# Four graph layers with residual norms on eight cores: full-height bias products, epsilon inside the statistics, a finer last half, new orders

## The chip, the cores and the metric

One Trainium2 chip, all eight cores. Sixteen graphs of 512 nodes are spread over the cores, two for each, called graph 0 and graph 1. No core talks to another. The metric is the device time in microseconds of the slowest core, as a median over runs.

## What is computed

Each layer's result is added to its input and normalised over the 128 features (mean and variance, epsilon 1e-5). Cut to what matters:

```python
def _layernorm(x, axis=-1, eps=1e-05):
    m = jnp.mean(x, axis=axis, keepdims=True); v = jnp.var(x, axis=axis, keepdims=True)
    return (x - m) / jnp.sqrt(v + eps)

# layer 0: 1x1 convolution, 17-tap convolution, distance-weighted messages, a GRU
s = x @ w_se.T + b_se
A = exp(-|s_i - s_j|^2) * mask
msg = relu(x @ w_msg.T + b_msg);  x_nmp = A @ msg
h = relu(bn1(conv1(x)));  x_conv = relu(bn2(conv2(h)) + x)
# gates r, z and the new state from [x_conv, x_nmp] and x; result (1 - z) * n + z * x
# layer 1: q, k, X = leaky_relu(x W); A = adj * sigmoid(q k / sqrt(128)), scaled by
#          d^-1/2 on both sides, d = row sums of A; result A_norm @ X
# layer 2: logmap0(x), product with adj, expmap0 and projection (norms, tanh, log)
# layer 3: A_hat = adj + I, scaled by its degrees; relu(A_norm @ (x W.T + b)) * mask
x = _layernorm(x + layer(x, ...))      # four times
```

## The kernel before

All data of a core stays on the chip once loaded. Every engine has one queue of small named steps, written out by hand as a list; a step waits on semaphores and raises others. The order of the lists is the schedule: nothing passes a waiting step on its own engine.

**TensorE.** `kept_warm(n)` issues n products of ones whose result nobody reads. `messages(g, half)` and `message_bias(g)` make x W_msg plus its bias; `first_conv(g, half)` the 1x1 convolution; `factors(g)` the projection for the distances, its bias as the last product of the group. Most products of layer 0 are triple (leading part by leading part, leading by rest, rest by leading), issued by `product` (L1182) and `taps` (L1188). The 17 taps are split into `sum_taps`, `even_taps` and `odd_taps`, three products a tap. Then `distances`, `summed_messages`, the gates (`..._of_state`, `..._of_messages`, `..._of_conv`), the transposes `state_by_nodes` and `first_norm_by_features`, `linear`, `queries`, `keys`, `attention`, `attention_degree` (products by a column of ones, L1394), `attended`, `supports` (both in `chunk_rows`, L1206), `last_aggregation` (L1417 to L1421) and `last_linear` (L1428). Two of the bias products have a stationary or moving operand of two rows only: `SE_BIAS` by `ONER[0:2, :]` (L1225), and `ONER[0:2, 0:P]` by `MSG_BIAS` (L1236); both biases lie in `BIAS_SPLIT`, a leading and a rest row.

**ScalarE** makes leading parts (copies to the product format), all functions (relu, exp, sigmoid, tanh, log), and reads PSUM: `leading_x`, `first_conv` (L510, L511), `leading_sum_weights`, `exps`, `sigmoids`, `support_norms`, `second_norm`, `third_norm`, `last_sums` (L601), `last_linear` (L607).

**VectorE** makes the rests (`rest_of_x`, `rest_of_h1`, `rest_of_sum`, ...), masks by the adjacency (`masked_weights` L815, `masked_attention` L867), residuals and statistics. A norm is `norm_stats` (L759, six numbers a chunk of 128 nodes) and `norm_moments`: an aggregation (L766) for each of two chunks, a wait for them, and an addition of epsilon (L769). The tangent map of layer 2 is a chain of two-column steps: `tangent_factor` (L918 to L928), `tangent_series` (L935 to L943), `tangent` (L950 to L956).

**GpSimd** takes the powers -1/2 and 1/2 (`rstd` L386, `deviation_and_rstd` L391, `attention_power` L418, `norm_power`, `degree_power`), and some large additions: `attention_sum` (L370), `own_loops` (L412, the identity added to the adjacency's diagonal blocks), two of `masked_weights`, `plain_weights`, `kept_state`.

**SyncE** issues all loads, in the order first weights, x of graph 0 in two halves, x of graph 1, biases, odd and even weights, adjacency, gates and the rest, and then four stores of half a graph (L296). `rstd(3, g, half)`, `output(g, half)` and `store(g, half)` close the kernel in halves of two chunks.

## Time and profile before

| | us |
|---|---|
| median of 3 runs | 113.91 |
| lowest and highest | 112.28, 114.07 |
| the profiled execution, its own time | 113.68 |
| its span on the slowest core | 111.3 |
| spans of its eight cores | 109.4 to 111.3 |

The time of an execution is longer than the longest span, by 2.4 us here: the span runs from the first to the last instruction of a core. Engines are PE (TensorE's products), PEld (its weight loads), DVE (VectorE), ACT (ScalarE), POOL (GpSimd) and SP (SyncE). The page gives the busy share of each; the view of cores gives span and mean granted clock of TensorE, as a share of 2.4 GHz.

### The profile page before, as it was taken

How to read it: one execution, taken by the hardware profiler on the slowest of the kernel's cores; microseconds unless marked ns; L12 is line 12 of the kernel's file. 1: busy time of each engine (PE TensorE's matmuls, PEld its weight loads, DVE VectorE, ACT ScalarE, POOL GpSimd, SP SyncE). 2: the span in 40 equal slices, each digit the busy share in tenths (PEclk: the TensorE clock that was granted, in tenths of full speed). 3: DMA queues.
4: the chain of work that ended last, by engine and by line, in shares of the span. 5: the costliest groups of instructions: out<-in, count | busy, mean ns of one | idle time of the engine just before them, and what ended most of it. 6: DMA issues, size and time to landing. Idle time of an engine off the chain costs nothing.

```text
span 111.2 us, 1863 instructions; the slowest of 8 cores (109.4 to 111.3 us)
## 1 busy us (share of the span) xinstructions
PE 99.2 (89%) x570; PEld 78.9 (71%) x570; DVE 81.9 (74%) x298; ACT 55.4 (50%) x121; POOL 46.9 (42%) x78
## 2 busy tenths in 40 slices
PE   5979999999999999999999998999999299899700
PEld 4866699997797865887446543997899099788500
DVE  3347799999984005687789705898899997799881
ACT  4148997089019161347647655501306715768610
POOL 5600000001990053008422876578128878760540
PEclk9999999999999999999999999999999967999975
DMA  3599999400000000000000000000000000000033
GB/s 92 70 309 290 288 340 295 152 0 0 3 0 0 6 0 0 0 0 0 3 0 0 0 0 6 0 3 0 0 9 0 0 0 0 0 0 3 0 94 94
DMA packets 3741, 5.72 MB, mean 51 GB/s; under 512 B 274, under 2 KB 1812, under 8 KB 3732
## 3 DMA queue, kind: packets, MB, share of 16 engines
q1 hardware_dynamic: 3732, 5.61, 17.3%
q8 instruction: 4, 0.07, 0.2%
q14 instruction: 5, 0.04, 0.1%
HBM read 5.09 MB, written 0.52 MB: 50 GB/s over the span
## 4 chain that ended last, share of the span: by engine, by line
PE 56%; DVE 19%; POOL 10%; issue 5%; DMA 4%; ACT 2%; POOLq 1%; SPq 1%; DVEq 0%; ACTq 0%
PE PS_CONV L1188 12%; PE PS_D L1182 10%; POOL LATE L370 7%; PE PS_D L1283 6%; PE PS_K L1188 5%; DMA X_IN<-in_xT 4%; PE PS_CONV L1206 3%; PE PS_K L1182 3%; PE PS_D L1206 2%; PE PS_D L1394 2%; PE PS_K L1417 2%; PE PS_D L1251 2%; DVE ST L759 2%; DVE A L867 2%; POOL D L418 2%
## 5 line engine op out<-in xcount | busy, mean ns | idle before, releaser
L386 POOL TENSOR_TENSOR SD<-MV,POW 128x2 f32<-128x2 f32 x12 | 8.5, 708 | 17.8 <-DVE MV L769 17.8
L375 POOL TENSOR_TENSOR WL<-LATE,WH 128x1152 fp32r<-128x1152 f32 x1 | 2.7, 2653 | 21.5 <-ACT WH L493 21.5
L1188 PE MATMUL PS_CONV<-H1H,WH 128*128 128x256 f32 x36 | 11.3, 314 | 0.0
L1188 PE MATMUL PS_CONV<-H1L,WH 128*128 128x256 f32 x36 | 10.1, 281 | 0.0
L1188 PE MATMUL PS_CONV<-H1H,WL 128*128 128x256 f32 x36 | 10.1, 280 | 0.0
L1195 PE MATMUL PS_D<-ONER 128*128 128x512 f32 x24 | 7.9, 474 | 1.4 <-POOL ONER L323 1.4
L1283 PE MATMUL PS_D<-A,MSG 128*128 128x512 f32 x16 | 7.7, 592 | 0.0
L1188 PEld LDWEIGHTS PS_CONV<-H1L,WH 128*128 128x128 f32 x36 | 6.8, 189 | 0.9 <-issue 0.7
L1188 PEld LDWEIGHTS PS_CONV<-H1H,WH 128*128 128x128 f32 x36 | 6.8, 188 | 0.9 <-issue 0.7
L815 DVE TENSOR_TENSOR A<-A,ADJ 128x512 f32<-128x512 f32 x6 | 7.2, 1258 | 0.0
L1195 PEld LDWEIGHTS PS_D<-ONER 128*128 128x128 f32 x24 | 5.2, 233 | 2.4 <-POOL ONER L323 1.4
L1206 PE MATMUL PS_CONV<-FX,ADJ 128*128 128x129 f32 x32 | 4.9, 318 | 2.1 <-DVE FX L956 2.1
L1188 PEld LDWEIGHTS PS_CONV<-H1H,WL 128*128 128x128 f32 x36 | 6.8, 189 | 0.0
L391 POOL TENSOR_TENSOR SD<-MV,POW 128x4 f32<-128x4 f32 x4 | 4.2, 1060 | 5.2 <-DVE MV L769 5.2
L1206 PEld LDWEIGHTS PS_CONV<-FX,ADJ 128*128 128x128 f32 x32 | 4.6, 226 | 2.5 <-issue 2.5
L867 DVE TENSOR_TENSOR A<-A,ADJ 128x512 f32<-128x512 f32 x8 | 6.2, 804 | 0.2 <-ACT A L567 0.2
L515 ACT ACTIVATE A<-PS_D 128x512 f32<-128x512 f32 x8 | 4.3, 604 | 3.6 <-PE PS_D L1251 3.6
L841 DVE SCALAR_TENSOR_TENSOR GT<-PS_D,FIRST,R 128x512 f32<-128x512 f32 x2 | 1.5, 750 | 6.1 <-ACT R L533 6.1
L586 ACT ACTIVATE T<-T,MINUS 128x2 f32<-128x2 f32 x4 | 1.2, 294 | 9.0 <-DVE T L928 9.0
L362 POOL TENSOR_TENSOR X_IN<-LATE,X_IN 128x512 f32<-128x512 f32 x2 | 2.6, 1294 | 6.8 <-ACT LATE L542 6.8
L1206 PEld LDWEIGHTS PS_K<-LATE,A 128*128 128x128 f32 x32 | 3.8, 191 | 1.9 <-DVE LATE L887 1.9
L572 ACT ACTIVATE LATE<-LATE,SHIFT,SD 128x128 f32<-128x128 f32 x8 | 3.5, 485 | 3.2 <-DVE SHIFT L910 3.2
(239 smaller groups left out, 314.4 us busy)
## 6 DMA issues: line engine op xcount, KB each, us to landing
ADJ<-in_adjT SPq DMA_DIRECT2D x2, 1024.0 KB, 12.6
LATE<-in_even SPq DMA_DIRECT2D x1, 576.0 KB, 8.0
LATE<-in_gates SPq DMA_DIRECT2D x1, 576.0 KB, 12.0
LATE<-in_odd SPq DMA_DIRECT2D x2, 256.0 KB, 5.9
out<-OUT SPq DMA_DIRECT2D x4, 128.0 KB, 2.0
X_IN<-in_xT SPq DMA_DIRECT2D x2, 128.0 KB, 3.7
X_IN<-in_xT SPq DMA_DIRECT2D x1, 256.0 KB, 5.4
WF<-in_plain SPq DMA_DIRECT2D x1, 256.0 KB, 13.3
```

Of the source, the lines that this page charges most:

```text
L370: Q.tensor_tensor(ASUM[g], A1[g][:, 0, :] if c == 1 else ASUM[g], A1[g][:, c, :], ALU.add).then_inc(ev["asum_ready"], 1)
L386: Q.tensor_tensor(SD[g][:, layer, 1, of_half(half)], MV[g][:, layer, 2, of_half(half)], POW[:, 1, 0:2], ALU.pow).then_inc(ev[f"ln{layer}_r ...
L391: Q.tensor_tensor(SD[g][:, layer, :, of_half(half)], MV[g][:, layer, 1:3, of_half(half)], POW[:, :, 0:2], ALU.pow).then_inc(ev[f"ln{layer} ...
L515: A(A0[g][:, c, :], DB[c][:, :], ACT.Exp).then_inc(ev["exp_ready"], 1)
L572: A(dst[g][:, c, :], src[g][:, c, :], ACT.Identity, bias=SHIFT[g][:, layer, c:c + 1], scale=SD[g][:, layer, 1, c:c + 1]).then_inc(ev[done], 1)
L815: V.tensor_tensor(A0[g][:, c, :], A0[g][:, c, :], ADJ[g][:, c, :], ALU.mult).then_inc(ev["a0_ready"], 1)
L867: V.tensor_tensor(A1[g][:, c, :], A1[g][:, c, :], ADJ[g][:, c, :], ALU.mult).then_inc(ev["a1_ready"], 1)
L1182: done = mm(out, wgt[i], mov[j], start=(first and k == 1), stop=(last and k == 3 * len(terms)))
L1188: last = mm(out, w[:, at_col + k * P:at_col + (k + 1) * P], h[:, k:k + PH], start=(k == 0 and i == 0), stop=(k == count - 1 and i == 2))
L1195: mm(out[:, :], ONER[:, 0:P], ONER[:, :], start=True, stop=True)
L1206: last = mm(out(c), adj[:, k, c * P:(c + 1) * P], moving[:, k, :], start=(k == 0 and c % 2 == 0), stop=(k == C - 1 and c % 2 == 1))
L1283: last = mm(NMR[g][:, :], MSG[g][:, c, :], A0[g][:, c, :], start=(c == 0), stop=(c == C - 1))
```

## The change

- `BIAS_SPLIT` becomes a tile of 128 rows. GpSimd sets it to zero, VectorE writes its two rows once `s_se_pad` is raised. Both bias products take all 128 rows of it and of the ones.
- The statistics of a chunk get a third group of three numbers, set once by GpSimd: count 0, mean 0, and 128 times epsilon as the sum of squares. The aggregation then gives mean and variance plus epsilon, straight into the places 0 and 2. In layers 0, 2 and 3 the addition L769 and its wait are gone; layer 1, which needs the plain variance too, aggregates six numbers and keeps it.
- The last half of graph 1 is normalised, written and stored by single chunks (five stores instead of four). ScalarE's `last_linear` of a second half waits for each chunk's product, and chunk 3 has a PSUM bank of its own.
- The lists of TensorE, ScalarE, VectorE and GpSimd are set anew. Fillers move: three `kept_warm(2)` instead of six ahead of and in `attended(1)`, one amid and three behind `supports(0)` instead of two, one ahead of the last aggregation.

```diff
-        BIAS_LEAD, BIAS_SPLIT = sb("BIAS_LEAD", [2, 2 * P], F32R), sb("BIAS_SPLIT", [2, 2 * P], F32R)
+        BIAS_LEAD, BIAS_SPLIT = sb("BIAS_LEAD", [2, 2 * P], F32R), sb("BIAS_SPLIT", [P, 2 * P], F32R)
-        ST = each("ST", [P, 4, C, 6])
+        ST = each("ST", [P, 4, C, 9])
...
         def last_bank(g, c):
-            return LAST[g] if c < C // 2 else K[g]
+            return (LAST[g], LAST[g], K[g], NMR[g])[c]
...
+            Q.memset(BIAS_SPLIT[:, :].bitcast(F32), 0.0).then_inc(s_se_pad, 1)
...
+            for g in range(G):
+                Q.memset(ST[g][:, :, :, 6:8], 0.0)
+                Q.memset(ST[g][:, :, :, 8], P * LN_EPS).then_inc(s_eps_set, 1)
...
+            def last_rstd(g, a, b):
+                pool.wait_ge(ev["ln3_eps"], nth(b - 1, g))
+                Q.tensor_tensor(SD[g][:, 3, 1, a:b], MV[g][:, 3, 2, a:b], POW[:, 1, 0:b - a], ALU.pow).then_inc(
+                    ev["ln3_rstd"], b - a)
...
             def norm_moments(layer, g, half):
                 n = half_of(half, g)
                 dve.wait_ge(ev[f"ln{layer}_stats"], n)
+                if layer != 1:
+                    dve.wait_ge(s_eps_set, G)
+                    for c in (2 * half, 2 * half + 1):
+                        last = V.bn_aggr(MV[g][:, layer, 0:3:2, c], ST[g][:, layer, c, :])
+                    last.then_inc(ev[f"ln{layer}_eps"], 1)
+                    return
...
-                mm(FACTORS[g][:, :], SE_BIAS, ONER[0:2, :], start=False, stop=True).then_inc(ev["g1_done"], 1)
+                mm(FACTORS[g][:, :], SE_BIAS, ONER[:, :], start=False, stop=True).then_inc(ev["g1_done"], 1)
...
-                mm(chunked(MSG_BANK[g]), ONER[0:2, 0:P], MSG_BIAS.unsqueeze(1).to_broadcast([2, C, P]), start=False,
+                mm(chunked(MSG_BANK[g]), ONER[:, 0:P], MSG_BIAS.unsqueeze(1).to_broadcast([P, C, P]), start=False,
```

The parts of the lists that the prediction speaks of, GpSimd first:

```diff
             batch_norms()
-            gate_biases()
             rest_of_gate_weights()
             masked_weights(1, 2)
+            plain_weights()
+            own_loops(0)
+            gate_biases()
             masked_weights(1, 3)
             kept_state(0)
-            plain_weights()
...
             attention_sum(0, 3)
+            own_loops(1)
             attention_power(0, 0)
...
             deviation_and_rstd(1, 1, 1)
-            own_loops(1)
             norm_power(0, 0)
```

ScalarE, at the start:

```diff
             leading_x(0, 1)
+            first_conv(0)
             leading_x(1, 0)
             leading_x(1, 1)
-            first_conv(0)
             leading_sum_weights(0)
-            first_conv(1)
             leading_sum_weights(1)
+            messages(0)
+            first_conv(1)
```

VectorE, around the masks, in the tangent chain and at the end:

```diff
             masked_attention(0, 3)
+            masked_attention(1, 0)
             attention_degree(0)
-            masked_attention(1, 0)
...
             conv_part(1)
+            conv_residual(0)
             masked_weights(1, 0)
-            masked_weights(1, 1)
-            conv_residual(0)
             rest_of_conv(0)
             rest_of_messages(0)
             reset(0)
+            masked_weights(1, 1)
...
+            second_norm_shift(0, 0)
+            attention_scale(1, 0)
+            scaled_attention(1, 0)
             tangent_series(0, 0)
...
             tangent_factor(1, 1)
+            degree_guard(0, 0)
+            tangent(1, 0)
             tangent_series(1, 1)
-            tangent(1, 0)
             tangent(1, 1)
...
             last_residual(1, 1)
+            last_norm_stats(1, 2, 3)
+            last_norm_stats(1, 3, 4)
+            last_norm_moments(1, 2, 3)
+            output(1, 0, 2)
+            last_norm_moments(1, 3, 4)
+            output(1, 2, 3)
+            output(1, 3, 4)
```

TensorE, at the start, around the queries and around the supports:

```diff
             kept_warm(8)
+            first_conv(0, 0)
+            kept_warm(2, K[1])
+            first_conv(0, 1)
             messages(0, 0)
-            kept_warm(2, K[1])
-            first_conv(0, 0)
             messages(0, 1)
-            first_conv(0, 1)
...
             new_of_conv(1)
+            linear(0)
             queries(0)
             keys(0)
             state_by_nodes(1, 0)
+            state_by_nodes(1, 1)
             attention(0, 0)
-            state_by_nodes(1, 1)
...
+            supports(0, 1, 0)
             kept_warm(2)
             supports(0, 0, 0)
             supports(0, 0, 1)
-            supports(0, 1, 0)
             supports(0, 1, 1)
             kept_warm(2)
             kept_warm(2)
+            kept_warm(2)
             supports(1, 0, 0)
+            supports(1, 1, 0)
             supports(1, 0, 1)
-            supports(1, 1, 0)
             supports(1, 1, 1)
```

## Rows read from the trace of the kernel before

**Rows 1.** The page: busy us, share and instructions of each engine

```profile
PE 99.2 (89%) x570; PEld 78.9 (71%) x570; DVE 81.9 (74%) x298; ACT 55.4 (50%) x121; POOL 46.9 (42%) x78
```

**Rows 2.** The view of cores: span, mean granted clock

```profile
core 3: 110.5 us, clock 0.989
core 6: 111.3 us, clock 0.975
```

**Rows 3.** Chain that ended last, core 6: start us, us, what

```profile
7.25 0.44 PE PS_D L1231 x4
...
53.89 0.43 DVE GT L847
...
61.39 1.66 POOL LATE L370
...
66.18 1.07 PE PS_D L1394 x8
...
67.71 1.75 POOL D L418 x2
```

**Rows 4.** Timeline of PE, core 6: start, duration, line, operation, operands

```profile
8.87 0.73 PE L1236 MATMUL PS_D<-BIAS_SPLIT,ONER 2*128 2x512 f32 x2
...
9.52 0.38 PE L1182 MATMUL PS_CONV<-XH,WH 128*128 128x256 f32 x1
...
10.57 0.39 PE L1182 MATMUL PS_D<-XL,WH 128*128 128x512 f32 x1
10.81 0.40 PE L1182 MATMUL PS_D<-XH,WL 128*128 128x512 f32 x1
11.13 0.49 PE L1225 MATMUL PS_D<-ONER,BIAS_SPLIT 2*128 2x512 f32 x1
11.55 0.50 PE L1182 MATMUL PS_D<-XH,WH 128*128 128x512 f32 x1
11.89 0.40 PE L1182 MATMUL PS_D<-XL,WH 128*128 128x512 f32 x1
```

**Rows 5.** Timeline of PEld, core 6: one weight load, idle before it

```profile
11.13 0.18 PEld L1225 LDWEIGHTS PS_D<-ONER,BIAS_SPLIT 2*128 2x128 f32 x1 [0.37 <-issue]
```

**Rows 6.** Timeline of ACT: second half of x, core 6, then core 3

```profile
4.87 0.42 ACT L478 ACTIVATE XH<-X_IN 128x256 fp32r<-128x256 f32 x1 [0.39 <-DMA X_IN<-in_xT]
...
6.81 0.42 ACT L478 ACTIVATE XH<-X_IN 128x256 fp32r<-128x256 f32 x1 [2.25 <-DMA X_IN<-in_xT]
```

**Rows 7.** Timeline of DVE, core 6: one of the masked weights

```profile
27.53 3.04 DVE L815 TENSOR_TENSOR A<-A,ADJ 128x512 f32<-128x512 f32 x1
```

**Rows 8.** Timeline of PE, core 6: linear(0)

```profile
59.11 1.05 PE L1199 MATMUL PS_D<-WF,X1T 128*128 128x128 f32 x8
```

**Rows 9.** Timeline of POOL, core 6: own_loops(1)

```profile
85.23 1.29 POOL L412 TENSOR_TENSOR ADJ<-ADJ,IDENT 128x512 f32<-128x512 f32 x1
```

**Rows 10.** Timeline of DVE, core 6: tangent chain of graph 1

```profile
85.24 1.28 DVE L943 SCALAR_TENSOR_TENSOR T<-T 128x2 f32<-128x2 f32 x1
...
87.13 0.14 DVE L935 SCALAR_TENSOR_TENSOR T<-T 128x2 f32<-128x2 f32 x1
...
87.69 0.16 DVE L950 TENSOR_TENSOR T<-T 128x2 f32<-128x2 f32 x1
```

**Rows 11.** Windows, core 6: busy PE, PEld, DVE, ACT, POOL, then the clock

```profile
88.80:90.70 1.90, 1.87 (x9) 1.90 (x10) 1.83 (x10) 0.45 (x3) 1.46 (x3) 0.50 0.00 0
```

**Rows 12.** Timeline of PE: first supports of graph 1, core 6, then core 3

```profile
88.83 3.61 PE L1206 MATMUL PS_CONV<-FX,ADJ 128*128 128x129 f32 x16 [2.10 <-DVE FX L956]
...
89.19 2.03 PE L1206 MATMUL PS_CONV<-FX,ADJ 128*128 128x129 f32 x16 [2.09 <-DVE FX L956]
```

**Rows 13.** Groups by line, DVE: count, busy us, mean ns, idle before

```profile
L766 DVE BATCH_NORM_AGGREGATE MV<-ST 128x2 f32<-128x6 f32 x32 | 3.9, 166 | 0.2
L769 DVE TENSOR_SCALAR MV<-MV 128x2 f32<-128x2 f32 x16 | 2.7, 169 | 0.6
```

**Rows 14.** Timeline of ACT, core 6: the last two residual inputs

```profile
105.43 0.63 ACT L607 ACTIVATE MSG<-PS_K,DM 128x128 f32<-128x128 f32 x2
```

More of the change, by code:

```diff
@@ L292, in load_plain_weights, with store @@
                 sp.dma_start(W_LESS, less_d).then_inc(s_less_w, 16)
-            def store(g, half):
-                sp.wait_ge(ev["out_ready"], nth(2 * half + 1, g))
-                sp.dma_start(out_d[g].rearrange("(h p s) d -> p s h d", p=P, s=2)[:, half],
-                             OUT[g][:, of_half(half), :]).then_inc(out_stored, 16)
+            def store(g, a, b):
+                sp.wait_ge(ev["out_ready"], nth(b - 1, g))
+                rows = out_d[g].rearrange("(h p s) d -> p s h d", p=P, s=2)[:, a // 2, a % 2:a % 2 + b - a]
+                sp.dma_start(rows, OUT[g][:, a:b, :]).then_inc(out_stored, 16)
             load_first_weights()
@@ L311, in _ @@
             load_plain_weights()
-            store(0, 0)
-            store(0, 1)
-            store(1, 0)
-            store(1, 1)
-            sp.wait_ge(out_stored, 2 * 16 * G)
+            store(0, 0, 2)
+            store(0, 2, 4)
+            store(1, 0, 2)
+            store(1, 2, 3)
+            store(1, 3, 4)
+            sp.wait_ge(out_stored, (2 * G + 1) * 16)
         @block.gpsimd
@@ L604, in last_linear @@
                 act.wait_ge(ev["dm_ready"], g + 1)
-                act.wait_ge(ev["hlin_done"], nth(2 * half + 1, g))
                 for c in (2 * half, 2 * half + 1):
+                    act.wait_ge(ev["hlin_done"], nth(c if half else 1, g))
                     A(RES[g][:, c, :], cols(last_bank(g, c), c), ACT.Relu, scale=DM[g][:, c:c + 1]).then_inc(ev["res_ready"], 1)
@@ L656, in _ @@
             sigmoids(0, 2)
-            linear(0)
             first_norm_by_features(1, 0)
             first_norm_by_features(1, 1)
+            linear(0)
             sigmoids(0, 3)
@@ L664, in _ @@
             sigmoids(1, 0)
+            linear(1)
             sigmoids(1, 1)
-            linear(1)
             sigmoids(1, 2)
@@ L685, in _ @@
             second_norm(1, 1)
-            third_norm(0, 0)
             support_tanh(1, 1)
@@ L689, in _ @@
             last_sums(0, 1)
+            third_norm(0, 0)
             last_linear(0, 0)
+            third_norm(0, 1)
             last_linear(0, 1)
-            third_norm(0, 1)
             last_sums(1, 0)
@@ L758, in norm_stats @@
                 for c in (2 * half, 2 * half + 1):
-                    last = V.bn_stats(ST[g][:, layer, c, :], src(c))
+                    last = V.bn_stats(ST[g][:, layer, c, 0:6], src(c))
                 last.then_inc(ev[f"ln{layer}_stats"], 1)
@@ L1003, in last_residual, with last_norm_stats, last_norm_moments, output @@
                     V.tensor_tensor(Z3[g][:, c, :], RES[g][:, c, :], X3[g][:, c, :], ALU.add).then_inc(ev["z3_ready"], 1)
-            def last_residual_stats(g, half):
-                dve.wait_ge(ev["z3_ready"], nth(2 * half + 1, g))
-                norm_stats(3, g, half, lambda c: Z3[g][:, c, :])
-            def output(g, half):
-                norm_apply(3, g, half, lambda c: Z3[g][:, c, :], OUT, ev["out_ready"])
+            def last_norm_stats(g, a, b):
+                dve.wait_ge(ev["z3_ready"], nth(b - 1, g))
+                for c in range(a, b):
+                    last = V.bn_stats(ST[g][:, 3, c, 0:6], Z3[g][:, c, :])
+                last.then_inc(ev["ln3_stats"], b - a)
+            def last_norm_moments(g, a, b):
+                dve.wait_ge(s_eps_set, G)
+                dve.wait_ge(ev["ln3_stats"], nth(b - 1, g))
+                for c in range(a, b):
+                    last = V.bn_aggr(MV[g][:, 3, 0:3:2, c], ST[g][:, 3, c, :])
+                last.then_inc(ev["ln3_eps"], b - a)
+            def output(g, a, b):
+                dve.wait_ge(ev["ln3_rstd"], nth(b - 1, g))
+                for c in range(a, b):
+                    V.tensor_scalar(OUT[g][:, c, :], Z3[g][:, c, :], MV[g][:, 3, 0, c:c + 1], SD[g][:, 3, 1, c:c + 1],
+                                    ALU.subtract, ALU.mult).then_inc(ev["out_ready"], 1)
             for g in range(G):
                 V.memset(X1T[g][96:P, :], 1.0)
+            first_weights()
             rest_of_x(0, 0)
-            first_weights()
             rest_of_x(0, 1)
             split_biases()
+            sum_of_h1(0)
             rest_of_x(1, 0)
             rest_of_x(1, 1)
-            sum_of_h1(0)
+            rest_of_sum_weights(0)
             leading_sum(0)
             rest_of_sum(0)
-            rest_of_sum_weights(0)
+            rest_of_sum_weights(1)
+            rest_of_h1(0)
             sum_of_h1(1)
@@ L1491, in _ @@
             update_of_messages(1)
-            reset_of_state(1)
-            new_of_state(1)
             state_by_nodes(0, 1)
             update_of_conv(1)
+            reset_of_state(1)
             reset_of_messages(1)
+            first_norm_by_features(0, 0)
             reset_of_conv(1)
-            first_norm_by_features(0, 0)
+            first_norm_by_features(0, 1)
             new_of_messages(1)
-            first_norm_by_features(0, 1)
             new_of_conv(1)
+            linear(0)
             queries(0)
```

169 lines of the change are left out of this document (79 added, 90 removed).

## The prediction

> **What bounds the kernel now.** I read the page first. TensorE is busy nine tenths of the span [rows 1], so the first question is where it is the bound and where it only waits warm. The view of cores comes next: eight cores end between 109.4 and 111.3 us, and those of low mean clock are not the ones of late data. Core 6 is the slowest with a clock of 0.975, core 3 ends at 110.5 with 0.989 [rows 2]. I follow these two through the sum, because the time is that of the slowest core.
>
> The chain of waits, in order of time, gives three stages. Until VectorE's GT at 53.89 us [rows 3] every piece of it is TensorE, without a wait: convolution taps, distances, gates. Here only fewer or shorter products help. From 53.9 to 88.8 us it runs through VectorE, GpSimd and short TensorE pieces: norm, attention sums, degrees, tangent map. From 88.8 us TensorE and VectorE alternate, until a norm, a power on GpSimd, the output and a store end it.
>
> **The bias products.** A product of full height and 512 columns starts 0.24 us after its neighbour (10.57 to 10.81). The two-row one starts 0.32 after its predecessor, holds the next off for 0.42, and that one the following for 0.34: 10.81 to 11.89 is 1.08 us where three full ones take 0.71, so 0.37 is lost [rows 4]. The weight load of a two-row product shows why: it sat idle 0.37 us and began with its own product, while its neighbours load ahead [rows 5]. The second factors product repeats this (0.38). The two message products take 8.87 to 9.52, 0.65 for 0.47, and lose about 0.1 at either end, 0.4 in all [rows 4]. Sum 1.1 us, all in the dense stage. Bounds: 0 (the height is not the reason) and 1.2. I take 1.1, since the loss sits at every edge between heights and nowhere else in that stretch. The new memset of the tile and the eight on the statistics cost GpSimd under 1 us before 3.2 us, when it waits for the first weights anyway. The Trainium skill ("TensorE: Matmul & The Clock Gate", Part 2) says that a weight load's time scales with its columns and that its row count does not matter; taken for the whole product, this makes the term 0.
>
> **The start of the order.** The second half of x is copied at 4.87 us on core 6, at 6.81 on core 3 [rows 6]. The convolution of graph 0 now stands ahead of four chunks of messages. Where x comes early this costs nothing. On core 3 first_conv(0, 1) can't start sooner than before, about 1 us after 6.81, and the messages (0.44 us a half in rows 3, twice) that used to fill that wait now follow it. Of 1.1 us core 3 keeps 0.3. ScalarE takes first_conv(0) ahead of x of graph 1, then both sum weights; walking its queue with its rows, the sums of graph 1 are ready 0.4 us before their taps. That is thin cover: each further 0.1 is a stall one for one. Even weights, stacked factors and masks come out 0.1 to 0.4 us ahead of use.
>
> **Conv, gates.** The products are the same in number, so order alone moves nothing while TensorE never waits. What could be late is rest_of_messages(0): plain_weights and own_loops(0) now stand on GpSimd ahead of masked_weights(1, 3), while VectorE does masked_weights(1, 0) and rest_of_conv(0). Such a pair collides: one 0.68 us product on VectorE took 3.04 beside GpSimd [rows 7]. Walked through, reset_of_state(0) is reached 0.3 us after its data. Taken as 0, bound 2.4 of loss.
>
> **Graph 1's first norm.** state_by_nodes(1, 1) leaves the shadow of attention(0, 0), and the epsilon addition goes. linear(0), 0.9 us from 59.11 to the next product, moves ahead of the queries [rows 8], and its cover is that attention is masked by VectorE only after the first norm. I get the first attention sum (61.39 in rows 3) 0.3 us earlier beyond the shift; bounds 0 and 0.6.
>
> **own_loops(1) moves.** Now: GpSimd's 1.29 us addition at 85.23 [rows 9] covers exactly a two-column VectorE operation that took 1.28 instead of 0.16 [rows 10], in the middle of the tangent chain of graph 1. It goes to just behind attention_sum(0, 3), where VectorE waits for the degree products (1.07 us in rows 3), two small steps of its own following. Hidden but for up to 0.4, if masked_attention(1, 0), now ahead of attention_degree(0), meets it; against that the two powers, 1.75 us in rows 3, the first beside that mask, get back toward twice the second's 0.70. Net gain 0.1 (from -0.4 to 0.4). In the tangent chain it gives 1.12. There tangent(1, 0) also passes tangent_series(1, 1), which takes from 87.13 to 87.69, 0.56 [rows 10]. scaled_attention(1, 0) ahead of tangent_series(0, 0) brings 0.2 more. Together 1.9 us until supports(1, 0, 0) starts.
>
> **The clock.** TensorE finishes its fillers and is idle 2.1 us until 88.83. On core 6 the granted clock is then 0.50, that is 1.2 GHz [rows 11]. Sixteen products take 3.61 us, on core 3, at 2.4 GHz, 2.03 [rows 12]. Of the 1.58 core 3 gives back 0.5 waiting for the scaled norm. With six fillers for four there, one group of supports moved behind a filler, and the tangent earlier, I find under 1 us idle: the clock stays. Gain 1.1 on core 6, 0 on core 3. Bounds 0 and 1.6.
>
> **Epsilon.** 32 aggregations of 166 ns and 16 additions of 169 ns [rows 13]; 12 additions go (layers 0, 2, 3), with the wait between. The chain meets one in each layer, the first is counted above: 2 x 0.17. The third group adds half as many inputs to an aggregation: between nothing and 0.08 us each; I take nothing. GpSimd starts the norm powers of graph 0 1.3 us sooner and the statistics in single steps save waits: with 0.3 for these, 0.6 in the stage after supports(1).
>
> **The tail.** last_linear(1, 1) by single chunks: RES starts at 105.43 [rows 14], the end is 5.87 after it. Chunk 3's aggregation now waits for output(1, 0, 2) (2 x 0.26 us) but its addition is gone, its power is one column (0.7 for two), and one output follows instead of two. The residuals still begin behind third_norm(1, 1). Gain 0.1, bounds -0.3 to 0.4. The fifth store is 64 KB after another; SP issues it in about 0.5 us and I see no gain in its landing.
>
> **Sum.** Core 6: 1.1 + 0.3 + 0.1 + 1.9 + 1.1 + 0.6 + 0.1 = 5.2, so 111.3 to 106.1. Core 3: 0.3 + 0.3 + 0.1 + 1.9 + 0 + 0.6 + 0.1 = 3.3, so 110.5 to 107.2. The core of late x becomes the slowest. The profiled execution took 113.68 us with a span of 111.3, 2.4 around it; the median of the runs is 113.91, 0.2 more. 107.2 + 2.4 = 109.6 us.
>
> **Rivals.**
> - The clock still falls ahead of supports(1). For it: another idle time, or one elsewhere, since many waits moved. Against: the gap is worked out at under half. A core like 6 ends at 107.2, but one with x late and a fallen clock at 108.3: 110.7 us.
> - The bias products bring nothing. The row that would bear it is the 0.19 us weight load, equal at both heights; against it are the edges. Core 3 then has 0.8 more than before at the start: 108.3 + 2.4 = 110.7. This is the rule of the Trainium skill cited above; by rows 4 and 5 the trace speaks against it.
> - Scattered stalls. The covers of 0.1 to 0.4 us are thin, and a walk sees too few waits. Three or four of 0.6 us: 111.8, within 2%.
> - Slower: GpSimd's run of masked_weights(1, 2), plain_weights and own_loops(0) starves VectorE near 33 us. If masked_weights(1, 0) and rest_of_conv(0) each lose the 2.36 us of rows 7, TensorE waits 4.4 in its dense stage, and its clock falls as in rows 11, another 1.6 by rows 12: 115.6. It decides from a stall of 4.3 us on. Against: both GpSimd additions are 1.29 us, and a VectorE operation waits for the one running.
>
> **Chances.** Forecast 0.60 (108.3 to 110.4), clock 0.08, bias 0.08, scattered stalls 0.15, slower 0.03, better than forecast (all cores of early x, upper bounds) 0.06. A measurement of this kernel tells about 2% from no change, which is 111.6. Faster holds the forecast, the better case, clock, bias and a bit of the stalls: 0.83; within 2%: 0.14; slower 0.03. The range reaches down to the better case and up to the stalls: 107.6 to 111.8.
>
> **What would show it.** The factors' bias product 0.24 us apart from both neighbours; the first queries product near 52.6 on cores of early x; no VectorE operation of 1.28 us in the tangent chain; supports(1, 0, 0) near 85.5 with the clock at 1.00; the first attention sum near 59.9; no aggregation followed by an addition but in layer 1; the slowest core one of late x. Wrong if TensorE shows waits before 50 us, if the clock falls elsewhere, or if the fifth store lengthens the end.

## The result and the profile after

The changed kernel takes 109.75 us in the median, the kernel before 113.91; the ratio is 0.967 with a 95% interval of 0.9615 to 0.9725. The profiled execution took 109.75 us. Ratios leave out executions over 1.5% above the kernel's fastest or with one die at a lower clock, while medians hold them: two of the changed kernel's five, 118.67 and 119.45 us, are of this kind.

The page of the profile after, busy us, share and instructions of each engine, answers to [rows 1] (it is the page of core 1, whose span is 107.0):

```profile
PE 96.6 (90%) x570; PEld 77.3 (72%) x570; DVE 76.3 (71%) x286; ACT 54.8 (51%) x121; POOL 48.5 (45%) x84
```

TensorE is busy 2.6 us less with the same 570 products, VectorE has the twelve additions less. The view of cores, span and mean granted clock, answers to [rows 2]:

```profile
core 3: 107.2 us, clock 0.996
...
core 6: 106.2 us, clock 0.995
```

Core 3 went from 110.5 to 107.2 and is now the slowest, core 6 from 111.3 to 106.2. How late x comes on a core differs between executions: core 3 copies the second half of x at 6.41 us here, at 6.81 before [rows 6], core 6 at 4.28 for 4.87. What lies around the span is 2.55 us (109.75 - 107.2).

The bias products, on core 4, in the timeline of TensorE (start us, us, engine, line, operation), answer to [rows 4]:

```profile
8.74 0.39 PE L1215 MATMUL PS_D<-XH,WL 128*128 128x512 f32 x1
8.97 0.39 PE L1258 MATMUL PS_D<-ONER,BIAS_SPLIT 128*128 128x512 f32 x1
9.20 0.28 PE L1215 MATMUL PS_CONV<-XH,WH 128*128 128x256 f32 x1
```

The bias product in the middle is 0.23 us apart from both neighbours. The windows of core 6 around supports(1, 0, 0) answer to [rows 11]: busy us of each engine, then the clock, the DMA share and GB/s.

```profile
84.00:85.00 1.00, 1.00 (x7) 0.82 (x6) 0.93 (x8) 0.69 (x5) 0.89 (x2) 1.00 0.00 0
85.00:86.00 1.00, 1.00 (x8) 0.77 (x7) 0.86 (x8) 0.98 (x3) 1.00 (x2) 1.00 0.00 0
86.00:87.00 1.00, 1.00 (x11) 1.00 (x10) 0.91 (x5) 0.62 (x2) 0.83 (x3) 1.00 0.00 0
```

The clock is 1.00 where it was 0.50, and so it is on all eight cores. Before, TensorE was idle for the same 2.1 us ahead of supports(1) on all eight, and the clock fell there on four. The chain of waits of core 6, answering to [rows 3], has a new tenant in the stage behind it (start us, us, what):

```profile
84.34 1.03 POOL T L415
85.37 0.71 POOL DIS L407
86.08 0.08 issue
86.17 0.22 POOL T L413
86.39 0.07 issue
86.46 1.15 POOL T L415
```

GpSimd's powers follow each other with no pause over 0.21 us, and the chain runs through them from 84.0 to 87.6 and from 90.8 to 95.6 us, with ScalarE and VectorE between.

**A table by stretch.** Within one kernel, the stretches behind the first tap product agree between cores to a few hundredths (the last three up to 0.2, and only where the clock is kept), while the start differs by core with the arrival of x. So the kernels are compared by medians over the eight cores, in us. The marks are starts: the first tap product, the last product of the gates (40.5 to 40.7 us behind the taps in every kernel), the first attention sum, attended(0), supports(1, 0, 0), last_linear(1, 1), and the end.

| kernel | first tap, least and most | gates to sum | sum to attended(0) | to supports(1) | to last_linear(1, 1) | to the end | tap to end |
|---|---|---|---|---|---|---|---|
| before | 12.17 to 13.25 | 7.93 | 8.11 | 19.32 | 14.80 to 15.85 | 6.49 | 97.20 to 98.38 |
| changed | 11.08 to 12.71 | 7.64 | 8.24 | 17.35 | 14.74 | 5.94 | 94.49 |
| changed, again | 11.09 to 14.54 | 7.64 | 8.24 | 17.35 | 14.74 | 5.92 | 94.49 |
| two-row bias | 12.32 to 15.43 | 7.64 | 8.24 | 17.35 | 14.75 | 5.94 | 94.57 |
| own_loops(1) late | 11.09 to 15.60 | 7.64 | 8.06 | 18.44 | 14.56 | 5.92 | 95.22 |
| epsilon added | 11.14 to 14.83 | 8.04 | 8.26 | 17.35 | 15.24 | 6.93 | 96.41 |
| first products as before | 11.95 to 12.78 | 7.64 | 8.24 | 17.34 | 14.75 | 6.00 | 94.55 |
| tail in halves | 11.14 to 12.60 | 7.64 | 8.24 | 17.34 | 14.69 | 6.39 | 94.89 |
| three edits | 12.02 to 13.15 | 7.64 | 7.78 | 17.35 | 15.25 | 5.63 | 94.27 |
| outputs on GpSimd | 11.43 to 13.04 | 7.64 | 7.80 | 17.34 | 14.59 | 7.26 | 95.26 |
| start as before | 11.42 to 12.35 | 7.64 | 7.80 | 17.35 | 14.74 | 5.93 | 94.07 |

The ranges in the row of before are the clock: 14.8 where it is kept, 15.8 to 15.85 where it falls.

### The profile page after: what moved, and what is told of

It is laid out like the page before. It is cut to its first block, busy times and chain, and to the rows that moved or that the text cites. A ratio compares the mean times of both kernels' runs of the same rounds, so it can differ in the third digit from the quotient of the medians.

```text
span 107.0 us, 1875 instructions; the slowest of 8 cores (105.4 to 107.2 us)
## 1 busy us (share of the span) xinstructions
PE 96.6 (90%) x570; PEld 77.3 (72%) x570; DVE 76.3 (71%) x286; ACT 54.8 (51%) x121; POOL 48.5 (45%) x84
## 4 chain that ended last, share of the span: by engine, by line
PE 55%; POOL 16%; DVE 14%; issue 4%; DMA 4%; ACT 2%; SPq 1%; POOLq 1%; DVEq 0%
PE PS_CONV L1221 12%; PE PS_D L1215 11%; PE PS_D L1316 6%; PE PS_K L1221 5%; DMA X_IN<-in_xT 4%; POOL LATE L375 4%; PE PS_K L1239 4%; POOL T L415 3%; POOL SD L396 3%; PE PS_D L1427 3%; PE PS_K L1215 3%; POOL SD L391 3%; PE PS_D L1239 3%; POOL DIS L407 2%; PE PS_D L1284 2%
## 5 line engine op out<-in xcount | busy, mean ns | idle before, releaser
L1221 PE MATMUL PS_CONV<-H1H,WH 128*128 128x256 f32 x36 | 10.9, 303 | 0.0
L391 POOL TENSOR_TENSOR SD<-MV,POW 128x2 f32<-128x2 f32 x8 | 5.6, 699 | 9.5 <-DVE MV L780 9.4
L1228 PE MATMUL PS_D<-ONER 128*128 128x512 f32 x24 | 8.4, 489 | 1.4 <-POOL ONER L324 1.4
L885 DVE TENSOR_TENSOR A<-A,ADJ 128x512 f32<-128x512 f32 x8 | 6.1, 790 | 3.0 <-ACT A L578 3.0
L396 POOL TENSOR_TENSOR SD<-MV,POW 128x2 f32<-128x2 f32 (+1 forms) x5 | 3.6, 726 | 4.4 <-DVE MV L1033 4.3
L1239 PE MATMUL PS_K<-LATE,A 128*128 128x128 f32 x32 | 4.3, 284 | 0.6 <-DVE LATE L905 0.6
L375 POOL TENSOR_TENSOR LATE<-A 128x512 f32<-128x512 f32 x2 | 3.3, 1652 | 3.4 <-DVE A L885 3.4
L849 DVE SCALAR_TENSOR_TENSOR XC<-PS_CONV,SC,XC 128x512 f32<-128x512 f32 x2 | 1.5, 746 | 4.7 <-PE PS_CONV L1221 4.7
```

Of the source, the lines that this page charges most:

```text
L375: Q.tensor_tensor(ASUM[g], A1[g][:, 0, :] if c == 1 else ASUM[g], A1[g][:, c, :], ALU.add).then_inc(ev["asum_ready"], 1)
L391: Q.tensor_tensor(SD[g][:, layer, 1, of_half(half)], MV[g][:, layer, 2, of_half(half)], POW[:, 1, 0:2], ALU.pow).then_inc(ev[f"ln{layer}_r ...
L396: Q.tensor_tensor(SD[g][:, 3, 1, a:b], MV[g][:, 3, 2, a:b], POW[:, 1, 0:b - a], ALU.pow).then_inc(ev["ln3_rstd"], b - a)
L885: V.tensor_tensor(A1[g][:, c, :], A1[g][:, c, :], ADJ[g][:, c, :], ALU.mult).then_inc(ev["a1_ready"], 1)
L1221: last = mm(out, w[:, at_col + k * P:at_col + (k + 1) * P], h[:, k:k + PH], start=(k == 0 and i == 0), stop=(k == count - 1 and i == 2))
L1228: mm(out[:, :], ONER[:, 0:P], ONER[:, :], start=True, stop=True)
```

## The experiments

Each was timed beside the kernel before on its own chip. A median holds the late starts of some cores, so small effects are read from the table.

### The changed kernel again

> The changed kernel as it is, timed beside the next three on one chip, so that their differences are taken on the same chip. Expected 109.7 us (109.4 to 110.0), 0.963 of the kernel before; slowest core 3 or one whose second half of x is late.

110.78 us, ratio 0.9637 (0.9584 to 0.969). The ratio repeats, but it rests on the three executions whose slowest core ends at 107.3 to 107.7; in the other three it ends at 108.5 to 109.0, and the median of all six is 1.0 higher than on the first chip. The cause is the start. On cores 5 and 7 the taps begin at 14.5 us. The timeline of TensorE on core 5, then its windows:

```profile
5.68 0.63 PE L1228 MATMUL PS_K<-ONER 128*128 128x512 f32 x2
7.67 0.55 PE L1215 MATMUL PS_CONV<-XH,WH 128*128 128x256 f32 x1 [1.36 <-DVE XL L798]
...
8.45 3.20 PE L1264 MATMUL PS_D<-FIRST,X_IN 128*128 128x128 f32 x16
```

```profile
7.00:8.00 1.00, 0.33 (x1) 0.36 (x2) 0.57 (x2) 0.07 (x1) 0.00 (x0) 0.83 0.99 193
8.00:9.00 1.00, 1.00 (x6) 1.00 (x6) 0.61 (x2) 0.24 (x1) 0.00 (x0) 0.50 1.06 308
```

x of the second half comes late, TensorE is idle for 1.36 us ahead of first_conv(0, 1), the clock goes to 0.50 (1.2 GHz) and the sixteen message products take 3.20 us; on core 4, whose clock stays, they take 1.95. Core 7 comes to the same time by another way, with 0.82 us of idle time. TensorE there:

```profile
5.39 0.42 PE L1215 MATMUL PS_CONV<-XL,WH 128*128 128x256 f32 x1
5.61 0.41 PE L1215 MATMUL PS_CONV<-XH,WL 128*128 128x256 f32 x1
...
8.47 3.10 PE L1264 MATMUL PS_D<-FIRST,X_IN 128*128 128x128 f32 x16
```

Its small products stand 0.22 us apart from the first convolution on, where they stand 0.12 apart on core 5 before its clock falls: this core has not left the lower level yet, and reaches 1.00 only near 10.9 us. Every core but these two is there by 7.3. The new order has put all messages behind the wait for x in both cases. How long the wait is does not settle it: in the profiled execution of the kernel without fillers below, core 2 waits 1.42 us at this place and keeps 1.00.

### The bias products on two rows

```diff
-mm(FACTORS[g][:, :], SE_BIAS, ONER[:, :], ...)
+mm(FACTORS[g][:, :], SE_BIAS[0:2, :], ONER[0:2, :], ...)     # the message bias alike
```

> The changed kernel with the four bias products back on two rows, nothing else. Theory (the height costs): 1.08 us from factors and messages together, so the product behind each bias product starts 0.34 to 0.42 us after it instead of 0.24, the weight load of the bias product begins with its own product, and the whole is 1.0 us slower (0.8 to 1.2), 110.75. Rival (row count does not matter, the gain came from the new order of these products): edges of 0.24 us remain and the time stays within 0.2 us of the changed kernel.

112.74 us, ratio 0.9817 (0.9764 to 0.987), where the changed kernel on the same chip has 0.9637; its median is 1.96 us lower. Part of this is later x, so the stretch decides: from first_conv(0, 1) to the first tap core 4 takes 6.23 us, and 5.18 in the changed kernel: 1.05. The weight loads, then the products:

```profile
9.64 0.18 PEld L1258 LDWEIGHTS PS_D<-ONER,BIAS_SPLIT 2*128 2x128 f32 x1 [0.37 <-issue]
10.05 0.19 PEld L1215 LDWEIGHTS PS_CONV<-XH,WH 128*128 128x128 f32 x1 [0.24 <-issue]
```

```profile
9.31 0.40 PE L1215 MATMUL PS_D<-XH,WL 128*128 128x512 f32 x1
9.64 0.49 PE L1258 MATMUL PS_D<-ONER,BIAS_SPLIT 2*128 2x512 f32 x1
10.06 0.39 PE L1215 MATMUL PS_CONV<-XH,WH 128*128 128x256 f32 x1
```

The products are 0.33 and 0.42 us apart where the full height has 0.23: at each change of height the weight load does not run ahead but starts with its own product. The price is the predicted 1.1, and the rival of no effect falls.

### The same edit alone in the kernel before

```diff
-BIAS_SPLIT = sb("BIAS_SPLIT", [2, 2 * P], F32R)
+BIAS_SPLIT = sb("BIAS_SPLIT", [P, 2 * P], F32R)     # zeroed by GpSimd; products over all rows
```

> The kernel before with its four bias products over a zeroed tile of full height, nothing else; all orders as before. Theory (each change of height costs a load that isn't pulled ahead): both message products and both factors products start 0.24 us apart from their neighbours, cores whose second half of x is early start their taps about 1.0 us sooner than the 12.85 of the kernel before (11.8), those of late x 0.7 to 1.0 sooner (12.5); nothing else moves, 97.25 us from the taps to the end where the clock is kept; the median is 0.7 to 1.1 us under the kernel before. Rival (row count does not matter): no difference. Rival (the weights and x come too late for it): taps sooner by under 0.3 on every core.

111.78 us, ratio 0.986 (0.9797 to 0.9923). From first_conv(0, 1) to the taps every core takes 4.36 to 4.39 us, where most took 5.42: again 1.05. The ratio is worth 1.6 us (0.9 to 2.3), which holds it. Against the expectation something else moved too: attended(0) to supports(1) is 0.31 shorter (19.01 for 19.32), for a reason that stays open. The stretch is the same on cores of early and of late x; in the old order messages lie on both sides of the wait. The clock still fell at supports(1) on six of the eight cores, after 1.85 us of idle time on all eight (tap to end 97.86 in the median, 96.8 and 97.0 on the two that kept it).

### own_loops(1) back behind deviation_and_rstd(1, 1, 1)

```diff
             attention_sum(0, 3)
-            own_loops(1)
             attention_power(0, 0)
...
             deviation_and_rstd(1, 1, 1)
+            own_loops(1)
```

> The changed kernel with own_loops(1) back behind the last deviation_and_rstd of layer 1, nothing else. Theory (collision in the tangent chain): one small VectorE operation near 84.5 us takes about 1.3 us instead of 0.16, supports(1,0,0) starts 0.9 to 1.1 later, attended(0) up to 0.3 sooner, and the end is 0.8 to 1.2 us later, 110.7. Rival A (GpSimd is now what bounds the last stage, so its own 1.3 to 1.7 us come on top there): 1.3 us or more later. Rival B (hidden by the fillers and by ScalarE): under 0.3 us.

111.72 us, ratio 0.9759 (0.9707 to 0.9811). The collision is back. GpSimd, then VectorE on core 5:

```profile
84.36 1.28 POOL L422 TENSOR_TENSOR ADJ<-ADJ,IDENT 128x512 f32<-128x512 f32 x1
```

```profile
84.12 0.16 DVE L958 SCALAR_TENSOR_TENSOR T<-T 128x2 f32<-128x2 f32 x1
84.38 1.28 DVE L961 SCALAR_TENSOR_TENSOR T<-T 128x2 f32<-128x2 f32 x1
85.58 0.15 DVE L936 SCALAR_TENSOR_TENSOR T<-SD 128x2 f32<-128x2 f32 x1
```

A two-column operation takes 1.28 us, as in [rows 10]. supports(1, 0, 0) starts 1.09 later (18.44 for 17.35); attended(0) comes 0.18 sooner and the stage behind supports(1) is 0.18 shorter: 0.72 in all from tap to end, a little under the expected 0.8 to 1.2. The Trainium skill ("SBUF — State Buffer", "Who interferes with whom") says that a VectorE instruction with two SBUF inputs contends with a GpSimd instruction that reads SBUF, and calls the contention an exclusive lock. The two rows agree: the VectorE operation, with two inputs from T, lasts as long as the addition beside it, 1.28 and 1.28.

### Epsilon by its own addition again

```diff
-    last = V.bn_aggr(MV[g][:, layer, 0:3:2, c], ST[g][:, layer, c, :])
+    last = V.bn_aggr(MV[g][:, layer, 0:2, c], ST[g][:, layer, c, 0:6])
+V.tensor_scalar(MV[g][:, layer, 2, ...], MV[g][:, layer, 1, ...], LN_EPS, None, ALU.add)
```

> The changed kernel with epsilon added by its own operation in layers 0, 2 and 3 (aggregation of two groups, then an addition), nothing else. My forecast's price, one 0.17 us addition in each layer on the path: first norm 0.17, later layers 0.17 each, and the last stage 0.17 for its single step: 0.5 us slower (0.35 to 0.7). Rival (the layers 0 and 2 additions lie beside GpSimd's chain of powers): only the last layer's counts, 0.2 us.

113.11 us, ratio 0.9864 (0.981 to 0.9918). From tap to end it is 1.9 us longer (96.41 for 94.49), nearly four times my 0.5: 0.40 at the first norm, 0.50 in the stage of the third norm, 0.99 in the tail. VectorE on core 3 in the tail, in this kernel and then in the changed one:

```profile
103.35 0.24 DVE L1026 BATCH_NORM_AGGREGATE MV<-ST 128x2 f32<-128x6 f32 x2
103.70 0.17 DVE L1029 TENSOR_SCALAR MV<-MV 128x2 f32<-128x2 f32 x1
103.81 0.49 DVE L1015 TENSOR_TENSOR XC<-MSG,GT 128x128 f32<-128x128 f32 x2
```

```profile
101.65 0.60 DVE L1039 TENSOR_SCALAR OUT<-XC,MV,SD 128x128 f32<-128x128 f32 x2
102.17 0.26 DVE L1033 BATCH_NORM_AGGREGATE MV<-ST 128x2 f32<-128x9 f32 x2
102.34 0.47 DVE L1021 TENSOR_TENSOR XC<-MSG,GT 128x128 f32<-128x128 f32 x2
```

The third group costs two aggregations 0.02 us (0.26 for 0.24). The addition is 0.17 but waits for the aggregation, and the next operation starts 0.46 behind the aggregation's start instead of 0.17: 0.29 lost. VectorE has hardly a gap in the tail until the last output, so the additions of both graphs and of all halves count, not one for each layer.

### The last half of graph 1 in one step

```diff
-            last_rstd(1, 2, 3)
-            last_rstd(1, 3, 4)
+            last_rstd(1, 2, 4)     # products, statistics, output and store alike
```

> The changed kernel with the last half of graph 1 again in one step of two chunks (last rectification waits for both products, one power of two columns, one store of 128 KB), statistics of nine numbers kept. The stretch from the last two products to the end is 6.46 us in the kernel before, 5.94 in the changed one, 6.93 in the changed one with its additions back. Theory (the third group gave this stretch its gain, the single chunks lose some of it): 5.6 to 5.95 us. Rival (the single chunks gave the gain): 6.2 to 6.5. My forecast's term for both together was 0.1.

110.37 us, ratio 0.9675 (0.9624 to 0.9726). The tail takes 6.39 us, not 5.94: the rival is right. Part of these 0.45 us lies behind the last output. The view of transfers of the changed kernel, core 3, gives KB each and median us from issue to landing:

```profile
out<-OUT SPq DMA_DIRECT2D x3, 128.0 KB, 1.9
...
out<-OUT SPq DMA_DIRECT2D x2, 64.0 KB, 1.6
```

The last store lands 1.57 us after its issue with 64 KB and 1.83 with 128 KB (medians over the cores of the two kernels). That is 0.26 of the 0.45; the other 0.19 is an earlier last output.

With the additions and halves (the kernel before, whose orders differ) the tail took 6.49, with additions and single chunks 6.93, with the third group and halves 6.39, with the third group and single chunks 5.94. So the single chunks bring 0.45 beside the third group. Against the kernel before, the third group with halves is worth 0.1 and the single chunks with additions lose 0.44, but no run has additions, halves and the new orders, so neither is separated from the orders. All together bring 0.55.

### TensorE's first products as before

```diff
-            first_conv(0, 0)
-            kept_warm(2, K[1])
-            first_conv(0, 1)
             messages(0, 0)
+            kept_warm(2, K[1])
+            first_conv(0, 0)
             messages(0, 1)
+            first_conv(0, 1)
```

> The changed kernel with TensorE's first products back in the order of the kernel before (messages(0,0), fillers, first_conv(0,0), messages(0,1), first_conv(0,1)), nothing else. Theory (the new order leaves TensorE idle for 1.4 us where the second half of x comes late, its clock falls, and the 16 message products and the first convolution run at 1.2 GHz): no core's first tap product starts after 13.0 us, against 14.5 on two cores of the repeated changed kernel; cores of early x start their taps 0 to 0.3 us later than 11.1; the slowest core ends by 107.5 and the median is 0.3 to 1.0 us under the changed kernel's on the same chip. Rival (late x costs its delay, whatever the order): taps at 14.5 on some cores again, same median.

110.16 us, ratio 0.9681 (0.9646 to 0.9716). No core of the profiled execution starts its taps after 12.78, and the slowest core ends at 107.4 to 107.7 in all six executions. In the repeated changed kernel it was 107.3 to 109.0, in its first executions of 109.6 to 109.75 us it was 107.0 to 107.2, all on other chips. So this order is the steadier one; that it is faster, as expected, is not shown. The cores of early x lost 0.9 where 0 to 0.3 was expected. One wait of 0.51 to 0.52 us is left, on six of the eight cores, here on core 7:

```profile
9.84 0.40 PE L1258 MATMUL PS_D<-ONER,BIAS_SPLIT 128*128 128x512 f32 x1
10.75 0.36 PE L1215 MATMUL PS_CONV<-XH,WH 128*128 128x256 f32 x1 [0.52 <-DVE XL L798]
```

first_conv(1, 0) waits for the low part of x of graph 1, which ScalarE and VectorE now split behind the first convolution's results and the sum of H1. The clock is 1.00 behind it.

The traces of all runs together bear this out. Seven profiled executions are of kernels with the messages of graph 0 behind first_conv(0, 1); 7 of their 56 cores start the taps at 14.4 us or later. On four of the seven the clock fell in an idle time of 1.36 to 2.55 us, three reached 1.00 only near 10.9. Of the 56 cores of the other seven, with messages ahead of it, none starts its taps after 13.25. The cores of the latest x compare directly: second half copied at 7.77, taps at 15.60 (own_loops(1) late, core 0); copied at 7.70, taps at 13.09 (kernel before with full height, core 4).

### More fillers in the kernel before

```diff
             kept_warm(2)
             kept_warm(2)
+            kept_warm(2)     # four times
             supports(1, 0, 0)
```

> The kernel before with four more pairs of filler products ahead of supports(1, 0, 0), six pairs in all, nothing else. Theory (the clock): supports(1) takes 3.8 us on every core where it took 3.8 to 5.5, its start moves by less than 0.1, the slowest core then ends where the cores of kept clock ended, 110.5 us or a little under, and the median is 0.5 to 0.9 us below the kernel before. Rival (the clock of this stretch isn't on the path, or falls anyway): no difference.

113.08 us, ratio 0.9942 (0.9913 to 0.9972): the median is 0.83 less, the ratio is worth 0.7 (0.3 to 1.0). The window of core 6 that [rows 11] show at 0.50, and TensorE there:

```profile
88.80:90.70 1.90, 1.90 (x19) 1.90 (x18) 1.86 (x11) 0.32 (x2) 1.45 (x3) 1.00 0.00 0
```

```profile
88.52 2.03 PE L1206 MATMUL PS_CONV<-FX,ADJ 128*128 128x129 f32 x16 [0.28 <-DVE FX L956]
```

The stage behind takes 14.80 to 14.81 us on all eight cores. The clock is a cause of its own, worth 1.0 us on a core where it falls (15.8 to 14.8) and about 0.7 on the time. On core 1 the clock fell all the same, at 76 us, ahead of the new fillers: its supports(1) starts 0.85 later than elsewhere, and it is the slowest core, 111.0.

### The changed kernel without its fillers there

```diff
-            kept_warm(2)     # all three ahead of supports(1, 0, 0)
             supports(1, 0, 0)
```

> The changed kernel without the three pairs of filler products ahead of supports(1, 0, 0), nothing else. They cover 1.6 us of about 2.0 in which TensorE waits there. Theory (the fillers keep the clock): the granted clock falls on some or all cores and supports(1) takes 4.6 to 5.5 us there instead of 3.8, and the end is 0.5 to 1.2 us later on those. Rival (the tangent chain is now so short that the idle time no longer lowers the clock): supports(1) 3.8 on all cores, no difference.

111.15 us, ratio 0.9756 (0.968 to 0.9833); the median holds late starts again (taps at 15.31 on core 0 of the profiled execution). Tap to end is 94.48, the changed kernel's 94.49. Core 6:

```profile
85.62 1.13 PE L1239 MATMUL PS_CONV<-FX,ADJ 128*128 128x129 f32 x8 [1.22 <-DVE FX L974]
```

```profile
85.00:86.00 1.00, 0.38 (x3) 0.41 (x4) 0.90 (x8) 0.98 (x5) 1.00 (x2) 1.00 0.00 0
```

TensorE is idle for 1.21 to 1.22 us and the clock stays at 1.00, on all eight cores. So the theory falls: in these runs either remedy was enough there, more fillers or a shorter tangent chain, and the changed kernel doesn't need its six.

### Three edits for more

```diff
+            own_loops(1)     # on GpSimd, right behind kept_state(1)
-Q.tensor_tensor(DIS[g][:, at], D[g][:, 4, at], POW[:, 1, 0:2], ALU.pow)
+Q.tensor_tensor(DIS[g][:, :], D[g][:, 4, :], POW[:, 1, :], ALU.pow)     # once for a graph
+            messages(0, 0) and messages(0, 1) ahead of first_conv(0, 1)
```

> The changed kernel with three edits, each in a stretch of its own. (1) messages(0,0) and messages(0,1) stand between first_conv(0,0) and first_conv(0,1) as further fillers: taps at most 13.0 us on cores of late x, 0 to 0.2 later on the others. (2) own_loops(1) stands right behind kept_state(1) on GpSimd, which is idle there for 4.9 us: the degree products to attended(0) take 2.94 us instead of 3.13, as in the kernel with own_loops(1) late, and the norm before takes no longer, 0.2 us gained. (3) The degree powers of a graph are one operation of four columns, 1.03 us for twice 0.70: GpSimd's chain of powers, which now bounds the stretch from supports(1) to the last products, is 0.7 shorter, and that stretch loses 0.3 to 0.7 us (14.74 us now from the start of supports(1)). Together 0.5 to 0.9 us, and the median 1 us or more under the changed kernel where x comes late. Rival: VectorE and ScalarE take over in the last stretch at once, under 0.2 us from (3).

109.47 us, ratio 0.9641 (0.9596 to 0.9685). From tap to end it is 0.22 us shorter, where 0.5 to 0.9 was expected. own_loops(1) ran in GpSimd's idle time at 52.2 and brought 0.46, more than twice the forecast. The kernel with it late shows 0.18 of that (8.06 for 8.24), which is its place behind the sums; the other 0.28 lies in the attention sums themselves (third sum done 4.79 us after the first began, 5.07 there), for a reason that no run isolates. The degree powers as one lost: the last two stretches take 15.25 + 5.63 for 14.74 + 5.94, 0.2 more. GpSimd, then VectorE on core 6:

```profile
52.22 1.29 POOL L421 TENSOR_TENSOR ADJ<-ADJ,IDENT 128x512 f32<-128x512 f32 x1
...
88.03 1.01 POOL L406 TENSOR_TENSOR DIS<-D,POW 128x4 f32<-128x4 f32 x1 [0.97 <-DVE D L976]
```

```profile
91.50 0.16 DVE L988 SCALAR_TENSOR_TENSOR D<-T 128x2 f32<-128x2 f32 x1 [0.62 <-ACT T L605]
```

The joint power needs the degrees of both halves, so GpSimd, saved 0.7 us of work, stands idle for 0.97, and the norm powers of graph 1 come later. VectorE then waits 0.62 for a tanh of ScalarE that needs one of them.

### The outputs of graph 0 on GpSimd

```diff
+                    Q.tensor_scalar(OUT[0][:, c, :], Z3[0][:, c, :], MV[...], SD[...], ALU.subtract, ALU.mult)
-            output(0, 0, 2)     # on VectorE, and output(0, 2, 4)
```

> The changed kernel with three edits: TensorE's first products in the order of the kernel before; own_loops(1) right behind kept_state(1); and the two outputs of graph 0 (four operations of 128 x 128) on GpSimd, behind the power of each, instead of on VectorE, which is busy without a gap from 96.4 us to the end. Expected: taps 12.0 to 12.8 on all cores, attention stretch 0.46 shorter as measured, and the last stretch, 5.94 us, together with the one before it 0.4 to 1.0 shorter, 93.0 to 93.6 from the taps to the end (94.47 now); median 108.6 to 109.2. Rival (VectorE's operations with two inputs collide with GpSimd's, or the powers of graph 1 queue behind the outputs): the last two stretches no shorter or longer, 94.0 or more.

110.57 us, ratio 0.9739 (0.9691 to 0.9788). The tail takes 7.26 us. GpSimd on core 6:

```profile
97.33 0.77 POOL L396 TENSOR_TENSOR SD<-MV,POW 128x2 f32<-128x2 f32 x1 [2.27 <-DVE MV L1041]
98.21 1.70 POOL L402 TENSOR_SCALAR OUT<-XC,MV,SD 128x128 f32<-128x128 f32 x2
99.88 0.70 POOL L396 TENSOR_TENSOR SD<-MV,POW 128x2 f32<-128x2 f32 x1
100.69 1.71 POOL L402 TENSOR_SCALAR OUT<-XC,MV,SD 128x128 f32<-128x128 f32 x2
102.37 1.23 POOL L396 TENSOR_TENSOR SD<-MV,POW 128x2 f32<-128x2 f32 x2
```

Two outputs take GpSimd 1.70 us, VectorE 0.60. The powers of graph 1 queue behind them, as the rival had it: 95.26 us from tap to end, 0.77 more than the changed kernel.

### The start as before, full bias height, own_loops(1) early

> The changed kernel with two edits: (1) everything up to the sum taps in the order of the kernel before, on TensorE, ScalarE and VectorE, the full height of the bias products kept; in the kernel before with full height this stretch took 4.37 us from first_conv(0, 1) to the first tap on cores of early and of late x, in the changed order up to 5.12 without an idle TensorE clock and 6.8 with one. (2) own_loops(1) right behind kept_state(1), which gave 0.46. Theory (where x is late, the new order of the start costs a wait for the low part of x of graph 1 behind the first convolution, and the clock): first_conv(0, 1) to taps 4.4 us (4.3 to 4.6) on every core, taps 11.3 to 12.6, 94.0 us from taps to end, slowest core 106.6 (106.2 to 107.0), median 109.0 (108.6 to 109.5), ratio to the kernel before 0.957. Rival (what follows is tuned to the new start): waits of 0.2 to 0.5 us among the taps, from taps to end 94.3 or more, median 109.5 or more.

109.41 us, ratio 0.9622 (0.958 to 0.9663). Five of eight cores take 4.36 to 4.43 us from first_conv(0, 1) to the taps, the others 4.55 to 5.17, the two longest of them where x was earliest (first_conv(0, 1) at 6.25 and 6.76). Tap to end is 94.07. The slowest core of the profiled execution:

```profile
core 5: 106.4 us, clock 0.983
```

The slowest core ends at 106.1 to 106.7 in the five executions of 109.2 to 109.7 us, where the changed kernel has 107.0 to 109.0 on other chips. The spans met the expectation; the median is 0.4 over it, since 2.6 to 3.3 us lay around the span here, for 2.0 to 2.9 in the changed kernel's executions. The intervals of this ratio and of the changed kernel's overlap, so a shorter time is not shown. By the span it is 0.7 us better than in the changed kernel's first executions (106.3 for 107.0 in the median), and 0.42 of that is measured from tap to end.

## Why the prediction was right, and where it was not

The forecast was 109.6 us, from 107.2 on core 3 and 106.1 on core 6; measured are 109.75, 107.2 and 106.2. The main terms are right, but that the sum is right to 0.15 us is partly luck: the stage behind supports(1) gave 0.53 less than forecast and the tail 0.45 more. Part of the fit by core is luck too: x came 0.4 us sooner on core 3 and 0.6 on core 6 than in the trace before.

- **The bias products**: 1.1 predicted, 1.05 measured, both when undone and when done alone. The step from the idle load of [rows 5] to the edges of [rows 4] holds. The Trainium skill ("TensorE: Matmul & The Clock Gate", Part 2) says that row count does not matter for a weight load: its duration agrees (0.18 for two rows, 0.19 for 128), but the time of the stretch doesn't follow from it. The same part says that a load is pulled ahead of products in flight when the row groups don't conflict or it goes to the background buffer. The load's idle time at a change of height, 0.37 us ahead of two rows and 0.24 behind them, is what a conflict would look like, which no run here isolates.
- **The start of the order**: core 3 was to keep 0.3 of 1.1; its first tap came 0.54 earlier (13.25 to 12.71). Of this 0.40 is x itself; from the copy of x to the tap it is 0.14 (6.44 to 6.30). Core 6, with x early, gained 1.28 (12.87 to 11.59). The thin cover that I saw was ScalarE's; what gave way was another, TensorE's ahead of first_conv(0, 1). The changed kernel's own trace shows it, 0.55 us of idle time on core 3 and 1.26 on core 1, which meets the prediction's sign of being wrong, a wait before 50 us, though the clock held. In the repeated kernel one core then ran its messages with the clock at 0.50 and another had not yet reached 1.00, and they ended at 108.9 and 109.0. That is the rival of a fallen clock, at a place I named only as "one elsewhere"; its 110.7 is near the repeated kernel's 110.78.
- **Graph 1's first norm**: 0.3 predicted, 0.29 measured. With the additions back the changed kernel loses 0.11 against the kernel before (8.04 for 7.93); the additions gave it all.
- **own_loops(1)**: the collision, 1.12 predicted, is 1.09. The whole way to supports(1, 0, 0) gave 1.84 (8.11 + 19.32 to 8.24 + 17.35) for 1.9 + 0.1. The net gain of 0.1 up to attended(0) was a loss of 0.13. In its new place own_loops(1) costs 0.18 against the late place and 0.46 against the one at 52 us.
- **The clock**: 1.1 predicted for core 6; its stage went from 15.79 to 14.74, 0.07 of that from elsewhere, so 1.0. The reason was half wrong: the shorter chain keeps the clock without the six fillers. And luck had a part in core 6 being a core that paid: after the same 2.1 us of idle time the clock fell on four cores of the kernel before and held on four.
- **Epsilon and the stage after supports(1)**: this step failed. I wrote 2 x 0.17 and 0.3 for "the statistics in single steps" and the powers, 0.6 in that stage; the stage gave 0.07 (14.81 to 14.74). Two sizes were off. An addition costs up to 0.29 with its wait, and every one on a full VectorE counts: 1.9 in all, 0.50 of it here. And with the additions back the changed kernel is 0.44 longer here than the kernel before (15.24 for 14.80). That its orders lose this is argued, not shown: the stage also begins 1.97 us sooner behind attended(0), and when supports(1) began 1.09 later it was 0.18 shorter. In the changed kernel GpSimd's chain of powers is on the path from 84 us on.
- **The tail**: 0.1 predicted, 0.55 measured, above the upper bound of 0.4. I counted an addition against a longer wait and saw no gain in the landing of the fifth store. It lands 1.57 us after its issue, where the last 128 KB of the kernel before took 1.86, and that is half of the gain.

The rival of scattered stalls did not come: on core 3 TensorE has no wait between 7.9 and 56 us. Nor did VectorE starve near 33 us: beside plain_weights and own_loops(0) one masking took 1.38 us instead of 0.68, and TensorE did not wait. That rival's 115.6 us would also have been within 2% of the kernel before, not slower by the measure the chances use.

## What to carry over

Keep the height of neighbouring products equal: with zero rows in the tile they stand 0.23 us apart, and each change of height costs 0.1 to 0.2 us more. Price a small dependent operation by the start of what follows it, not by its busy time, and count each one on an engine that has no gap. Look at the last transfer as well: half the size landed 0.26 us sooner. And where inputs arrive at different times on different cores, put independent products ahead of the wait: the time is that of the latest core, and an order that helps the early ones can leave a late one at half the clock.

## What was unexpected of the hardware

- The same idle time gave either clock. At the start 1.36 us halved it on one core and 1.42 us on another did not; ahead of supports(1) 2.1 us halved it on four cores of eight and 1.85 on six of eight, while 1.22 did so on none.
- A last store of 64 KB landed 1.57 us after its issue, one of 128 KB 1.83.
- An addition that keeps VectorE busy for 0.17 us delayed what followed by 0.29, as it waited for the operation just before it.
- GpSimd needs 0.85 us for a 128 x 128 subtract and multiply (1.70 for two), VectorE 0.30; but a power of one column still costs GpSimd about 0.6 and one of four columns 1.03, so fewer, wider powers save its time only if their inputs come together.
